# Attention with a gated feed-forward: an early copy of a query product among the exponentials, and a subtraction behind the minima

## The edit

Two orders are changed, and no operation is added or left out. For n = 2 to 6 the copy of product 1 goes from the start of unit n - 1 to between the second and the third exponential of the unit before. In every unit whose number leaves 2 when divided by four, as long as values are made, the subtraction that makes the lower values' low part goes behind the minima.

```diff
+EARLY_COPIES = range(2, LAG + 2)
...
             def exps(n):
                 for g, (i, b_, col, at) in enumerate(SCORE_TILES):
                     width = (i + 1) * P
+                    if g == 2 and n + 1 in EARLY_COPIES:
+                        copy_p1(n + 1)
                     if g != 2:
                         act.wait_ge(maxed, TT * n + EXP_AFTER[g])
...
-                if u > 0:
+                if u > 0 and n not in EARLY_COPIES:
                     copy_p1(n)
...
                     second_v_lo(p)
+                    if u % TT == 0:
+                        lower_v_lo(p)
+                maxima(n)
+                if v and u % TT == 2:
                     lower_v_lo(p)
-                maxima(n)
                 invert_sums(n, 0)
```

## The computation

```python
q = einsum('bpd,hde->bphe', xn, W_Q) + b_Q        # k and v likewise
scores = where(causal, einsum('bqhe,bkhe->bhqk', q, k) / sqrt(128), -1e5)
z = einsum('bkhe,bhqk->bqhe', v, softmax(scores))
s = einsum('bqhe,hed->bqd', z, W_O) + b_O
g = silu(((silu(xn @ gate_w.T * gate_s) * (xn @ up_w.T * up_s)) @ down_w.T) * down_s)
out = x + s * g
```

## Baseline

| | before |
|---|---|
| median of three runs | 1089.47 us (1088.67 to 1091.89) |
| span of the profiled execution | 1087.3 us |
| TensorE matmuls (PE) busy | 1065.5 us, 98% |
| VectorE (DVE) busy | 809.1 us, 74% |
| ScalarE (ACT) busy | 737.2 us, 68% |
| GpSimd (POOL) busy | 187.9 us, 17% |

### Profiler output for the unedited kernel

One profiled execution on the slowest core, in us unless ns is written; L12 is line 12 of the kernel. 1 busy time (PEld: TensorE's weight loads), 2 busy tenths in 40 slices (PEclk: granted clock), 3 DMA queues, 4 the chain that ended last, 5 costly groups with the idle time before them and its releaser, 6 DMA issues.

```text
span 1087.3 us, 21479 instructions
## 1 busy us (share of the span) xinstructions
PE 1065.5 (98%) x7484; PEld 707.7 (65%) x7484; DVE 809.1 (74%) x2012; ACT 737.2 (68%) x1833; POOL 187.9 (17%) x179
## 2 busy tenths in 40 slices
PE   6999999999999999999999999999999999999998
PEld 3444444447777777677777777777777777777764
DVE  7777776776777777777777777777777777776876
ACT  7846565556677777767777777777766666666662
POOL 1000202010001122122212212231000001144434
PEclk9999999999999999999999999999999999999999
DMA  7336667587868879778886897869667667868766
GB/s 280 138 77 184 152 207 182 179 252 195 192 174 215 192 170 245 180 198 204 240 208 165 218 230 164 227 178 261 151 131 201 139 149 183 232 164 225 221 163 171
DMA packets 318676, 207.66 MB, mean 191 GB/s; under 512 B 251888, under 2 KB 284912, under 8 KB 318064
## 3 DMA queue, kind: packets, MB, share of 16 engines
q1 hardware_dynamic: 295872, 179.51, 66.3%
q10 hardware_dynamic: 19344, 15.86, 4.5%
q0 software_dynamic: 3360, 11.01, 2.8%
HBM read 109.87 MB, written 34.60 MB: 133 GB/s over the span
## 4 chain that ended last, share of the span: by engine, by line
PE 81%; ACT 7%; DVE 5%; DMA 4%; issue 1%; POOL 1%; SPq 1%; ACTq 0%; DVEq 0%
PE bank L743 73%; PE bank L934 8%; ACT arena L1317 2%; DMA split_qk<-w_out 1%; ACT arena L1331 1%; POOL arena L630 1%; DMA arena<-arena 1%; DVE arena L1412 1%; DMA split_v<-w_out 1%; ACT w_out L1152 1%; SPq L572 1%; DVE w_out L1428 1%; DVE bank L1715 0%; DMA split_o<-w_out 0%; DMA arena<-x_dram 0%
## 5 line engine op out<-in xcount | busy, mean ns | idle before, releaser
L743 PE MATMUL bank<-XT,arena 128*128 128x256 f16 (+2 forms) x1872 | 311.1, 314 | 1.6 <-ACT arena L1191 0.9
L743 PE MATMUL bank<-arena 128*128 128x512 f16 (+2 forms) x1136 | 269.2, 377 | 0.6 <-DVE arena L1536 0.4
L743 PEld LDWEIGHTS bank<-XT,arena 128*128 128x128 f16 (+1 forms) x1872 | 179.4, 98 | 111.6 <-issue 6.0
L1317 ACT ACTIVATE arena<-bank,neg_max 128x512 f32<-128x512 f32 (+3 forms) x256 | 132.8, 525 | 138.3 <-DVE neg_max L1715 138.3
L743 PE MATMUL bank<-ST,arena 128*128 128x256 f16 x1536 | 199.4, 273 | 1.7 <-ACT arena L1270 1.2
L743 PEld LDWEIGHTS bank<-arena 128*128 128x128 f16 x1136 | 110.9, 98 | 107.0 <-issue 1.3
L743 PEld LDWEIGHTS bank<-ST,arena 128*128 128x128 f16 x1536 | 147.3, 98 | 27.7 <-ACT arena L1274 4.9
L1715 DVE CUSTOM_DVE_ANT_0 bank<-bank,mask 128x512 f32<-128x512 f32 (+3 forms) x256 | 118.1, 517 | 21.0 <-PE bank L743 20.8
L1732 DVE SCALAR_TENSOR_TENSOR arena<-arena,inv_sum 128x512 f16<-128x512 f32 (+3 forms) x256 | 125.8, 553 | 9.1 <-ACT arena L1331 7.1
L1331 ACT ACTIVATE arena<-arena,inv_sum 128x512 f16<-128x512 f32 (+3 forms) x256 | 122.5, 558 | 0.0
L934 PE MATMUL bank<-arena,V 128*128 128x512 f16 x756 | 113.3, 299 | 2.5 <-DMA arena<-arena 2.0
(11 more groups left out here) (132 smaller groups left out, 1547.0 us busy)
## 6 DMA issues: line engine op xcount, KB each, us to landing
arena<-split_qk SPq DMA_DIRECT2D x64, 896.0 KB, 5.3
w_in<-attn_w_dram SPq DMA_DIRECT2D x64, 256.0 KB, 4.4
split_qk<-w_out ACTq DMA_DIRECT2D x28, 256.0 KB, 3.6
arena<-ffn_w_dram SPq DMA_DIRECT2D x8, 768.0 KB, 4.6
arena<-x_dram SPq DMA_DIRECT2D x20, 256.0 KB, 3.7
split_qk<-w_out SPq DMA_DIRECT2D x18, 256.0 KB, 4.0
parked_silu<-arena ACTq DMA_DIRECT2D x4, 1024.0 KB, 4.3
arena<-split_o SPq DMA_DIRECT2D x4, 1024.0 KB, 6.0
```

The source lines that it names most:

```text
L743: mm = nc.tensor.matmul(out, stationary(a, k), moving(b, k), start=first and n == 0 and i == 0, stop=last and n == len(tiles) - 1 and i == ...
L1317: e = nc.scalar.activation(probs[:, at:at + width], SC[b_][:, col:col + width], ACT.Exp, bias=neg_max[:, i:i + 1], scale=-1.0, accum_out=r ...
```

## On the chip

About level: a run takes 0.35% less time than it did.

| | before | after |
|---|---|---|
| median of the runs compared | 1089.18 us (1087.66 to 1091.94, 8 runs) | 1085.95 us (1082.88 to 1086.95, 8 runs) |
| ratio, 95% interval | | 0.9965 [0.9953, 0.9977] |
| span of the profiled execution | 1087.3 us | 1084.3 us |
| TensorE matmuls busy | 1065.5 us | 1063.6 us |
| VectorE busy | 809.1 us | 799.5 us |

The kernel became 0.35% faster, by an interval that goes from 2.5 to 5.1 us (0.0023 and 0.0047 of 1089.18 us). VectorE's instructions are the same 2012, and yet it is busy 9.6 us less. In the new profile L1271 is the copy of product 1, L1275 that of product 6, L1655 the sum that takes up product 1's copy, L1707 the subtraction and L1718 the minima.

What follows compares the result with a forecast made beforehand. TensorE was taken to set the pace from the sixth unit on, ScalarE's chain in the early units. Gains of 0.2 + 0.6 + 0.4 = 1.2 us led to 1088.2 us, range 1086.0 to 1090.4 us.

Steps and rivals of the forecast that it cites:

- the early copies: Units before the output projection: moving product 1's copy ahead of two small exponentials nets zero to 0.4 us; 0.2 us summed.
- ScalarE's sum of exponentials, copy and splits: Early units: this sum sets the period and stays the same, so TensorE starts sooner and waits longer at product 5.
- The gain of a tenth in each unit: Five early units: about 0.1 us from each, less some tenths where ScalarE waits among the exponentials for product 1.
- The sum: Whole kernel: expected gains of 0.2 + 0.6 + 0.4 = 1.2 us.
- that wait: All five early units: ScalarE stands about a microsecond among the exponentials, for product 1, which would bring 1094 us.
- the 0.6 us of unit 2: Unit 2: scores are ready and the chain passes through VectorE, so moving the 0.68 us subtraction gives about 0.6 us, once.
- the 0.4 us for all later units: Later units of this kind: TensorE hides the subtraction, except 0.5 us of waits for the lower keys' low part; 0.4 us summed.

## Looking back

### Why the prediction missed: the subtraction was priced where GpSimd was still

**The main cause.** A unit's length is counted here from one start of the weighing of the values to the next. In units 6, 22 and 38 the subtraction of the lower values' low part, ahead of the minima, overlapped a GpSimd subtraction and took 1.66 to 1.67 us instead of 0.68 us. The minima began about a microsecond late, with them the exponentials and the whole chain of the next unit on ScalarE. Behind the minima the subtraction meets an idle GpSimd and takes 0.69 us; the next unit is 0.67 to 0.69 us shorter each time. That alone makes some 2.0 of the 3.2 us that the trace shows. With the order on VectorE left alone and only GpSimd held back until the subtraction is done, those three units are shortened by the same 0.69, 0.68 and 0.68 us, and the kernel takes 1086.54 us, ratio 0.9973 [0.9964, 0.9983]. The Trainium skill states the rule behind it in "SBUF — State Buffer", section "Who interferes with whom": a VectorE instruction with two inputs in SBUF contends with a GpSimd instruction that reads SBUF for a pair of ports that is held as an exclusive lock, and the order of issue decides which of the two blocks. The trace agrees: 1.67 us beside GpSimd, 0.68 us without, for the subtraction with two SBUF operands, and 0.70 us beside GpSimd for the minimum, whose scores lie in a TensorE bank. In all 16 instances of the kernel before that took 1.62 us or more the subtraction ended 0.54 to 0.56 us after the GpSimd instruction, however long that took (1.15 to 1.28 us): it stood still until GpSimd was through.

**Right in the mechanism, with the sign missed: the early copies.** The prediction said that ScalarE's sum of exponentials, copy and splits keeps its length, so that TensorE would start sooner and wait longer further on, and put zero to 0.4 us on them. With the copies alone the kernel took 1089.32 us against 1089.37 us. At the one place that the prediction had read, TensorE began product 6 at 300.46 instead of 301.12 us, and product 6 was copied out at 302.73 instead of 302.75 us. The gain of a tenth in each unit did not come; instead ScalarE stood for about 0.2 us among the exponentials of unit 1 until product 1 was there, and units 2 and 4 were each 0.2 us longer. The sum had 0.2 us of gain here. The prediction had named that wait as a danger, at about a microsecond in each of five units, which was far too large.

**Right by itself, lost in the sum: the 0.6 us of unit 2.** The prediction held that in unit 2 the scores are ready when the subtraction runs, so that moving it gives 0.6 us once. The subtraction was in the chain of waits there, with no GpSimd work beside it, and took 0.68 us. Moved alone, it made the unit that follows 0.61 us shorter, and 0.40 us together with the early copies. So these two terms, 0.8 us in the forecast, brought 0.0 us over units 1 to 5 of the changed kernel: the copies cost 0.4 us in units 2 and 4 and took 0.2 us of the subtraction's gain in unit 3.

**Wrong: the 0.4 us for all later units.** The prediction said that in later units TensorE hides the subtraction, but for the small waits that were listed for the lower keys' low part. This is the term that took the forecast outside its range: it measured 3.06 us, over seven units (0.69, 0.13, 0.67, 0.14, 0.67, 0.40 and 0.36 us). The time came 2.25 us below the forecast; 0.3 us of that is the median before, 1089.18 us in this comparison, where the forecast had started from 1089.47 us, and the 0.8 us of early gain that did not come hid a part of the miss. Two readings led to the term.

First, one duration was taken for all instances. The 0.68 us came from unit 2; over its 32 instances the same line took from 0.68 to 2.03 us with a median of 1.16 us, as this view of the line in the kernel before shows (shortest, median and longest in ns), followed by the same line in the kernel after:

```profile
L1704 DVE TENSOR_TENSOR V<-arena,V x32: 681/1156/2028, 263.6 to 1039.8; 128x512 f16<-128x512 f32 x32
```

```profile
L1707 DVE TENSOR_TENSOR V<-arena,V x32: 684/689/2000, 263.8 to 1036.9; 128x512 f16<-128x512 f32 x32
```

What the single instances take above 0.68 us sums to 17.2 us before and 7.6 us after. The difference, 9.6 us, is as much as VectorE's busy time fell by (809.1 to 799.5 us): it was standing time, counted as busy. At 0.68 us the step would have held for five of the seven units: with GpSimd held back the subtraction took that time at its old place, and units 7, 15, 23, 31 and 39 lost nothing to it.

Second, TensorE's listed waits were taken as a ceiling of what later units could give: 0.5 us for the lower keys' low part, and 199.71 of 200 us busy. That ceiling does not hold. TensorE in unit 7 of the kernel before shows a single wait, of 0.15 us, and the unit lost 0.69 us. TensorE there, before:

```profile
348.67 0.82 PE L743 MATMUL bank<-arena,XT 128*128 128x256 f16 x6
349.52 1.48 PE L743 MATMUL bank<-ST,arena 128*128 128x256 f16 x12
350.84 0.82 PE L743 MATMUL bank<-arena,XT 128*128 128x256 f16 x6
351.68 0.83 PE L743 MATMUL bank<-ST,arena 128*128 128x256 f16 x6
...
354.96 2.11 PE L743 MATMUL bank<-arena 128*128 128x512 f16 x9
357.22 0.38 PE L743 MATMUL bank<-K_hi,Q_hi 128*128 128x512 f16 x1 [0.15 <-DVE K_lo L1678]
```

and after:

```profile
348.93 0.82 PE L744 MATMUL bank<-arena,XT 128*128 128x256 f16 x6
349.58 1.47 PE L744 MATMUL bank<-ST,arena 128*128 128x256 f16 x12
350.89 0.82 PE L744 MATMUL bank<-arena,XT 128*128 128x256 f16 x6
351.55 0.82 PE L744 MATMUL bank<-ST,arena 128*128 128x256 f16 x6
...
354.81 2.10 PE L744 MATMUL bank<-arena 128*128 128x512 f16 x9
356.80 0.38 PE L744 MATMUL bank<-K_hi,Q_hi 128*128 128x512 f16 x1
```

From start to start the three steps take 0.85, 0.84 and 2.26 us before and 0.65, 0.66 and 1.99 us after. That is 0.20 + 0.18 + 0.27 = 0.65 us, of which the idle time shows 0.15: a matmul's recorded length reaches past the time at which the next could start (after the change, six products recorded with 0.82 us are followed 0.65 us behind their start), and covers a short wait. The chain of waits of the kernel before had shown it: from the minima of units 6, 22 and 38 on it ran over ScalarE and VectorE for more than ten microseconds each time (from 346.08 to 357.09 us for the first, where the last piece is the lower keys' low part). The prediction priced these stretches by the listed waits.

**Which units feel it.** In the kernel before, the subtractions of units 10 and 26 also took 1.66 and 1.62 us, and units 11 and 27 lost only 0.02 us each (12.42 us before, 12.40 us after). In units 7, 23 and 39 ScalarE has two scalings and two splits of weights on top of its other work, in units 15 and 31, which lost 0.13 and 0.14 us, two splits, and in units 11 and 27 one split: the more ScalarE has to do, the less slack there is to take up the late start. This is read from the traces and was not put to an experiment. The 0.40 and 0.36 us of units 55 and 59 also follow subtractions of 2.03 and 2.00 us beside GpSimd work in the kernel before, 0.69 us after; they have no experiment of their own.

### What to carry to other kernels

Before a VectorE instruction is priced, look at the spread of its line over the whole kernel, and where the longest instance is over twice the shortest, see what GpSimd does at those times: moving either of the two was worth 0.67 to 0.69 us here in each of three units in which the instruction's place by itself cost nothing. Whether a saturated TensorE loses time in a unit is read from the start of one unit to the start of the next, compared with like units, and not from its idle time. An operation that only changes its place in the serial chain of the engine that sets the pace gave nothing here, though 1.2 us of waits were listed for it.

### What was not expected of the hardware

GpSimd stretched a VectorE subtraction of two SBUF operands from 0.68 to between 1.62 and 2.03 us, and this time stands in the subtraction's own length and not as idle time before it. Which of the two has to wait is not told by the records' starts alone: in unit 58 of the kernel before the subtraction's record begins at 1013.95 us, 0.15 us ahead of GpSimd's at 1014.10 us, and takes 2.00 us, while in unit 18 it begins 0.08 us ahead, at 500.45 us, and takes 0.68 us. The lengths tell it: in unit 18 GpSimd's instruction takes 1.73 us, where the same instruction took 1.26 us in unit 14 with the subtraction standing still beside it. What decides in such close cases was left open.
